# Routing in fewer portions of VectorE over the first shared tiles, and the sixteenth shared tile behind the first turn of sorted rows

## The edit

The eight portions of routing over tiles 0 to 4 become five over tiles 0 to 3 (first logits, then the whole first choice, at tile 0; the whole second choice at tile 1; tile counts and first slots at tile 2; second slots and tile offsets at tile 3), and TensorE finds the ranks at tile 2 in place of 3. The sixteenth shared tile leaves the row of the other fifteen: every engine does it behind the first turn of sorted rows. On TensorE the order becomes down of tile 14, turn(0), up and turn of tile 15, turn(1), down of tile 15, then the experts. Work, shapes and DMAs stay as they were.

```diff
--- before.py
+++ after.py
@@ -679,7 +679,7 @@
                             act.wait_ge(s["logits"], g - 1)
                         nc.scalar.activation(turned_logits[:, g % 2, :], banks[0:E, 6 + g % 2, :], ACT.Copy)\
                             .then_inc(s["lt_sb"], 1)
-                for i in range(NT):
+                def shared(i):
                     act.wait_ge(s["sgate"], i + 1)
                     if i == 0:
                         act.wait_ge(s["logits"], 4)
@@ -713,8 +713,11 @@
                     nc.scalar.activation(ehh[:], banks[:, 5, :].rearrange("p (c k t) -> p c k t", c=2, k=HC),
                                          ACT.Copy).then_inc(s["eht_hi"], 1)
 
-                act.wait_ge(s["sy"], NT)
+                for i in range(NT - 1):
+                    shared(i)
+                act.wait_ge(s["sy"], NT - 1)
                 x_hi(0, 0)
+                shared(NT - 1)
                 with act.Fori(0, NP // 2 - 1) as m:
                     i = 2 * m
                     for par in range(2):
@@ -1034,10 +1037,10 @@
 
                 s_up(0)
                 s_turn(0)
-                for i in range(1, NT):
+                for i in range(1, NT - 1):
                     s_up(i)
                     s_down(i - 1)
-                    if i == 3:
+                    if i == 2:
                         find_ranks()
                     s_turn(i)
                 eh2 = eh[:].rearrange("p e w -> p (e w)")
@@ -1092,8 +1095,12 @@
 
 
 
+                s_down(NT - 2)
+                turn(0)
+                s_up(NT - 1)
+                s_turn(NT - 1)
+                turn(1)
                 s_down(NT - 1)
-                turn(0)
                 pe.wait_ge(split_exp, 2 * (f + 1) * E)
                 pe.wait_ge(s["slots"], 3)
                 regs = {}
@@ -1101,7 +1108,7 @@
                     if p % 2 == 0:
                         four = experts_of(p)
                         regs[p], regs[p + 1] = four[0:2], four[2:4]
-                    if p + 1 < NP:
+                    if 1 <= p < NP - 1:
                         turn(p + 1)
                     up(p, p % 2, regs[p])
                     if p >= 1:
@@ -1444,20 +1451,31 @@
                 nc.vector.memset(sh[:, SF:SC * P], 0.0)
                 nc.vector.memset(pick_bf[:, NT, :], 0.0)
 
-                routing = {0: ((first_logits,), (first_place, "m1")), 1: ((mark_first,), (second_logits,)),
-                           2: ((first_place, "m2"), (mark_both,)), 3: ((count_tiles,), (first_slots,)),
-                           4: ((pick_slots, "oh2", "sl2", slot2), (tile_offsets,)),
-                           6: ((pick_weights,), None)}
+                def first_choice():
+                    first_place("m1")
+                    mark_first()
+                    second_logits()
+
+                def second_choice():
+                    first_place("m2")
+                    mark_both()
+
+                def second_slots():
+                    pick_slots("oh2", "sl2", slot2)
+                    tile_offsets()
+
+                routing = {0: ((first_logits,), (first_choice,)), 1: ((second_choice,), None),
+                           2: ((count_tiles,), (first_slots,)), 3: ((second_slots,), None), 6: ((pick_weights,), None)}
                 for e in range(POOL_PIECES[f], E):
                     n = N_RES + f * E + e
                     routing[expert_split[f][e]] = ((split_piece, n, 0), (split_piece, n, 1))
-                for i in range(NT):
+                def shared(i):
                     dve.wait_ge(s["ssilu"], i + 1)
                     dve.wait_ge(s["sup"], i + 1)
                     if i >= 1:
                         dve.wait_ge(s["sht_ps"], i)
                     nc.vector.tensor_tensor(sh[:, 0:SF], sg[:], banks[:, 4, 0:SF], ALU.mult).then_inc(s["shid"], 1)
-                    if i >= 1:
+                    if 1 <= i < NT - 1:
                         s_out(i - 1)
                     before_lo, after_lo = routing.get(i, (None, None))
                     if before_lo:
@@ -1467,9 +1485,9 @@
                         .then_inc(s["sht_lo"], 1)
                     if after_lo:
                         after_lo[0](*after_lo[1:])
-                s_out(NT - 1)
-
-
+                for i in range(NT - 1):
+                    shared(i)
+                s_out(NT - 2)
                 link(nc.vector.memset(ehid[:], 0.0))
 
                 def x_lo(p, par):
@@ -1495,7 +1513,9 @@
                         .then_inc(s["ey_sb"], 1)
 
                 x_lo(0, 0)
+                shared(NT - 1)
                 x_lo(1, 1)
+                s_out(NT - 1)
 
 
                 dve.wait_ge(s["marks_in"], 16)
```

## What the kernel has to compute

```python
x = L0_attn_x
x = x + 0.5 * _L0_ffn_ref(_layernorm(x), gate_w, shared_wg, shared_wu, shared_wd, exp_wg, exp_wu, exp_wd)
x = x + _L0_attn_ref(_layernorm(x), Wqkv, bqkv, Wo, bo)
x = x + 0.5 * _L0_ffn_ref(_layernorm(x), ...)          # the same weights

def _L0_ffn_ref(...):                                  # T = 2048 tokens, 8 experts, top 2
    scores = jax.nn.sigmoid(xf @ gate_w.T)
    topk_w, topk_idx = jax.lax.top_k(scores, TOP_K)
    topk_w = topk_w / (topk_w.sum(axis=-1, keepdims=True) + 1e-20)
    topk_w = topk_w * SCALE
    shared_out = jax.nn.silu(xf @ shared_wg.T) * (xf @ shared_wu.T) @ shared_wd.T
    h = jax.nn.silu(jnp.einsum('td,efd->etf', xf, exp_wg)) * jnp.einsum('td,efd->etf', xf, exp_wu)
    all_out = jnp.einsum('etf,edf->etd', h, exp_wd)
    picked = all_out[topk_idx, jnp.arange(T)[:, None]]
    routed_out = (topk_w[..., None] * picked).sum(axis=1)
    return (shared_out + routed_out).reshape(B, S, D)
```

## Baseline

| what | us or share |
|---|---|
| median of 3 runs | 671.32 (669.68 to 672.7) |
| time of the profiled execution | 670.17 |
| its span | 668.4 |
| mean granted TensorE clock | 0.881 |
| PE busy | 528.2 us, 79% |
| VectorE (DVE) busy | 411.4 us, 62% |
| ScalarE (ACT) busy | 268.0 us, 40% |
| GpSimd (POOL) busy | 243.2 us, 36% |
| indirect DMAs of sorted rows, L535 (POOL) | 64 issues, 64.7 us, 1010 ns each |
| turns of sorted rows, L1061 | 1% of the chain that ended last |

### One profiled run, no edit

One profiled execution on the slowest core, in us unless ns is written; L12 is line 12 of the kernel. 1 busy time (PEld: TensorE's weight loads), 2 busy tenths in 40 slices (PEclk: granted clock), 3 DMA queues, 4 the chain that ended last, 5 costly groups with the idle time before them and its releaser, 6 DMA issues.

```text
span 668.4 us, 11318 instructions
## 1 busy us (share of the span) xinstructions
PE 528.2 (79%) x3970; PEld 434.5 (65%) x3970; DVE 411.4 (62%) x822; ACT 268.0 (40%) x432; POOL 243.2 (36%) x322
## 2 busy tenths in 40 slices
PE   0889977999944558889989989765889958999930
PEld 0479867999943436645666655433488957999930
DVE  5667763555538896675686776324567643555537
ACT  1753432333324134654565545612563422333310
POOL 0325760444452444343342322300026750444430
PEclk9989996999985757979999989965699986999985
DMA  6583856666426856256157240000113735444239
GB/s 226 173 244 102 244 183 133 206 206 206 159 102 223 106 72 93 43 60 97 35 66 97 44 55 3 2 1 24 52 39 109 220 133 93 127 127 127 79 119 314
DMA packets 63711, 79.26 MB, mean 119 GB/s; under 512 B 16429, under 2 KB 50157, under 8 KB 63661
## 3 DMA queue, kind: packets, MB, share of 16 engines
q1 hardware_dynamic: 54716, 57.79, 38.1%
q0 software_dynamic: 6816, 18.69, 7.7%
q10 hardware_dynamic: 2128, 2.10, 1.0%
HBM read 34.27 MB, written 31.34 MB: 98 GB/s over the span
## 4 chain that ended last, share of the span: by engine, by line
PE 38%; DVE 15%; POOL 5%; DMA 4%; issue 4%; ACT 3%; SPq 1%; DVEq 0%; POOLq 0%; ACTq 0%
PE banks L331 7%; PE banks L333 6%; PE banks L332 6%; PE banks L880 6%; DVE smax L1168 5%; POOL sorted_x L535 5%; PE banks L861 3%; PE banks L830 2%; DVE x L1313 2%; PE banks L1061 2%; DMA eh<-token_y 1%; DVE x L1307 1%; PE banks L1079 1%; PE banks L891 1%; DVE loT L1142 1%
## 5 line engine op out<-in xcount | busy, mean ns | idle before, releaser
L542 POOL DMA_INDIRECT token_y<-ys,goal x78 | 74.8, 959 | 122.0 <-DVE ys L1494 110.4
L1168 DVE TENSOR_REDUCE smax<-banks 128x2 f32<-128x1024 f32 (+2 forms) x80 | 96.3, 1217 | 33.1 <-PE banks L844 32.7
L599 ACT ACTIVATE prob<-banks 128x1024 f32<-128x1024 f32 x80 | 80.2, 1026 | 32.8 <-PE banks L861 32.7
L535 POOL DMA_INDIRECT sorted_x<-xn,slot x64 | 64.7, 1010 | 26.1 <-issue 18.9
L476 POOL TENSOR_SCALAR_AFFINE_SELECT prob<-prob 128x256 f32<-128x256 f32 x96 | 36.7, 406 | 75.7 <-ACT prob L599 75.2
L331 PE MATMUL banks<-eh,exh 128*128 x156 | 56.0, 359 | 0.0
L332 PE MATMUL banks<-el,exh 128*128 x156 | 52.4, 336 | 0.0
L333 PE MATMUL banks<-eh,exl 128*128 x156 | 52.2, 335 | 0.0
L861 PE MATMUL banks<-qst,kst 50*128 50x512 f32 (+3 forms) x256 | 41.1, 381 | 13.3 <-DVE smax L1168 11.8
L331 PE MATMUL banks<-eh,ehh 128*128 x156 | 44.2, 283 | 4.1 <-DVE ehl L1487 4.1
L713 ACT ACTIVATE ehh<-banks 128x512 fp32r<-128x512 f32 x40 | 23.9, 598 | 57.2 <-PE banks L1079 57.2
(11 more groups left out here) (176 smaller groups left out, 1378.8 us busy)
## 6 DMA issues: line engine op xcount, KB each, us to landing
stage<-sorted_x SPq DMA_DIRECT2D x40, 256.0 KB, 2.9
stage<-w_exp SPq DMA_DIRECT2D x16, 608.0 KB, 4.6
sorted_x<-blank SPq DMA_DIRECT2D x1, 5160.0 KB, 20.7
sorted_x<-blank SPq DMA_DIRECT2D x4, 1290.0 KB, 7.7
qst<-hiT SPq DMA_DIRECT2D x32, 128.0 KB, 4.0
kst<-hiT SPq DMA_DIRECT2D x32, 128.0 KB, 6.0
eh<-token_y SPq DMA_DIRECT2D x8, 512.0 KB, 7.3
x<-x_in SPq DMA_DIRECT2D x4, 512.0 KB, 5.7
```

The lines of the kernel that those rows point to most:

```text
L535: pool.indirect_dma_start(out=sorted_x[f], out_offset=bass.IndirectOffsetOnAxis(ap=slot[:, i:i + 1], axis=0), in_=xn[:, i, :], in_offset=N ...
L542: pool.indirect_dma_start(out=token_y, out_offset=bass.IndirectOffsetOnAxis(ap=goal[:, 2 * p + c:2 * p + c + 1], axis=0), in_=ys[p % 2][:, ...
L599: nc.scalar.activation(prob_all[:, (ROW_UNITS * g + u) % NPR, :, :], pair_of("score", g, u), ACT.Exp, scale=HD ** -0.5).then_inc(s["p"], 1)
L1168: nc.vector.tensor_reduce(dst, o, X, ALU.max).then_inc(s["mx"], 1)
```

## Timing with the edit

New time over old: 1.0102, so slower.

The changed kernel took 675.42 us in the median of 13 runs (673.61 to 679.15), the kernel before 669.69 us in the median of 13 (663.26 to 677.23). The ratio is 1.0102, with a 95% interval of 1.0071 to 1.0132: about 6.8 us slower. This ratio and those of the experiments compare only the runs of each kernel that lie within 1.5% of its fastest, which are 6 of 12 for the two kernels whose medians are given as 665.52 and 673.55 us, so that a ratio can differ from that of the two medians.

What follows compares the result with a forecast made beforehand. The prediction took the 64 indirect DMAs to bound both mixtures; -2.4 us for earlier slots and +2.2 us for the moved tile gave -0.2 us in each, about -0.5 us in all: 670.8 us, within 666.8 to 675.0 us.

Steps and rivals of the forecast that it cites:

- 2.4 us gained by earlier slots: Scatter and first turn, each mixture: one shared tile's step fewer ahead of the first slots gains 2.4 us (1.6 to 3.2).
- 2.2 us lost by the moved tile: Between turn(0) and first expert matmul, each mixture: sixteenth tile costs 2.2 us, after part comes back in the experts.
- strongest way to slower: Each mixture: slots only 1.6 us earlier, tile at 1.2 GHz costs 4.7 us; plus 3.1 us each, 677.5 us; slower 0.18.
- the sorted rows set the start of the experts: Ahead of turn(0): indirect DMAs bound both mixtures; TensorE idles 2.10 and 6.52 us for sorted rows, shared tiles off the path.
- 1.5 us at full clock: Moved tile behind turn(0): 3.17 us less the 1.63 us wait it fills adds 1.5 us at the full clock.
- 4.7 us at half: Moved tile behind turn(0): wholly at granted clock 0.50 it would cost 2 x 3.17 - 1.63 = 4.7 us.
- a tile's 3.17 us in the row: Shared tiles on TensorE: one tile's step takes 3.17 us from one product to the next, used as the moved tile's cost.
- the 1.63 us ahead of turn(1): TensorE's wait for the low part ahead of turn(1), 1.63 us, which the moved tile was to fill.
- the clock would be at 1.2 GHz behind the idle: Behind turn(0): the idle ahead of it remains, and the granted clock behind such idle is 0.50.
- nothing changes outside the mixtures: Rest of the kernel: the sum counts only the mixtures, -0.2 us in each, about -0.5 us in all.

Runs made afterwards that it cites:

- the two kernels whose medians are given as 665.52 and 673.55 us: Against the kernel before: new routing, second mixture's second expert split at tile 2, 665.52 us; whole new routing, tile moved in first mixture only, 673.55 us.

## Looking back

### Why no change was forecast and it became 1% slower

The forecast was, in each mixture, 2.4 us gained by earlier slots and 2.2 us lost by the moved tile, so no change.

**The main cause.** The moved tile went out of time in which TensorE waited and into the path between the first turn of sorted rows, turn(0), and the first expert product. The new routing alone took 0.996 of the time before; the move on top of it made that 1.0102, 1.42% or 9.5 us more. The move without the new routing took 1.0086. The traces show where (us; all four are single executions, and "experts" runs from the first expert product to the last high part):

| stretch | before | new routing alone | after | after, TensorE kept busy ahead of turn(0) |
|---|---|---|---|---|
| start to first shared product | 35.3 | 35.0 | 35.1 | 34.9 |
| first mixture: to turn(0) | 66.0 | 64.9 | 63.7 | 65.4 |
| turn(0) to first expert product | 3.0 | 2.6 | 7.4 | 6.1 |
| experts | 86.7 | 84.7 | 84.1 | 86.2 |
| attention | 296.4 | 299.4 | 299.1 | 292.8 |
| second mixture: to turn(0) | 64.4 | 63.6 | 63.7 | 64.3 |
| turn(0) to first expert product | 3.5 | 3.5 | 9.4 | 6.1 |
| experts | 85.8 | 83.7 | 82.8 | 82.5 |
| rest | 27.3 | 27.0 | 28.2 | 27.0 |
| whole span | 668.4 | 664.4 | 673.4 | 665.3 |

Between new routing alone and the whole change lie 9.0 us: 3.0 in the first mixture, 5.0 in the second and 1.2 in the rest. The distance from turn(0) to the first expert product grew by 4.8 and 5.9 us. Of these, 1.2 and 3.3 us went away where matmuls whose result is thrown away kept TensorE busy ahead of turn(0) and its clock at 2.4 GHz. So in the second mixture over half of the added distance is the clock, and in the first most of it is the order of the work. The ratio of the kernel kept busy, 1.0038, does not give the clock's share of the time, since 6.3 of the 8.1 us between its trace and the one after the change lie in attention. The forecast's strongest way to slower, slots only 1.6 us earlier and the tile at its full 4.7 us, is what the second mixture came near to (0.75 and 5.9 us, of which the experts gave some back).

**That the sorted rows set the start of the experts: right for the kernel before, and in part after.** TensorE waited 6.52 us for them in the second mixture before and 6.42 us after, 2.10 and 2.43 us in the first. But the load of these rows also waits until every expert is split. In the first mixture after the change it was issued at 95.85 us, right behind the end of VectorE's last split at 95.71 us. With the tile moved in the first mixture only, and the same routing, it was issued 2.2 us after the last scatter had landed (98.49 to 100.65 us). So the scatters were no longer alone in setting the start. With the new routing and the tile in its row, turn(0) of the first mixture followed the last down product without idle.

**That scatter and first turn start 2.4 us earlier in each mixture: 2.3 and 0.75 us, and the first with some luck.** Counted from the first shared product, turn(0) came 66.0 us behind it before and 63.7 after in the first mixture. In the second it came 64.4 and 63.7, though the first slots were 3.4 us earlier (17.45 to 14.01 us). The forecast followed VectorE and left out GpSimd, which issues the scatter: its second expert split hangs on the silu of shared tile 3, and with more routing ahead of it that tile came later. The split ran from 503.95 to 506.94 us, while the slots were ready at 503.42. With that split put behind tile 2 the scatter started 2.4 us earlier; that the time fell with it is not shown (0.9908, interval 0.986 to 0.9955, against 0.996, interval 0.9922 to 0.9998). In the first mixture, too, GpSimd was still splitting when the slots were written at 50.10 us, until 51.35 us. And the 2.3 us there are the better of two cases: before the change the clock stood at 1.2 GHz for 3.4 us around shared tile 2 (from 44.7 us), and after it did not. In the three other traces with the new routing (with TensorE kept busy, with the second split at tile 2, with the tile moved in the first mixture only) it did, and there the slots came 1.4 us later and turn(0) 65.4 to 67.2 us behind the first shared product.

**What the new routing gave.** The forecast had 4.8 us in all from the earlier start. Routing alone made the two mixtures 6.5 us shorter, but turn(0) came only 1.1 and 0.9 us earlier, and 4.1 us came from the experts, which ran at a granted clock of 1.00 and 0.99 in place of 0.95. Attention took 3.0 us back; by the ratio, 0.996, the whole gain was 2.7 us.

**That the moved tile costs 2.2 us in each mixture, less than its 1.5 us at full clock and 4.7 us at half would average: mis-sized, and the main error.** Beside the same routing with the tile in its row it cost 3.0 and 5.0 us. Two parts of the term failed. First, even at 2.4 GHz the first expert product stood 6.1 us behind turn(0), 3.5 us more than the 2.6 us with the tile in its row, where the forecast had 1.5 us. The forecast took a tile's 3.17 us in the row, where each tile's waits are covered by its neighbour's matmuls. Alone the tile has no neighbour: in the trace with the clock held it takes 3.7 us of matmuls, and 0.67 us of waiting for the product on VectorE and 0.73 us for the low part on top. Only the 1.63 us ahead of turn(1) were there to be filled. At 1.2 GHz, in the second mixture, the distance grew by 5.9 us where the forecast had 4.7 us at most. Second, the forecast took 2.2 us in place of 4.7, because the experts would then run less at the low clock. Against the kernel before they did take 2.6 and 3.1 us less, but 2.0 and 2.1 us of that came with the new routing alone, where nothing is paid for it, and the move added 0.6 and 1.0 us.

**That the clock would be at 1.2 GHz behind the idle: right, and too small in the sum.** In the second mixture after the change it fell at 548.7 us, while TensorE waited for the rows, and was back at 562.3 us; the first expert product stands at 562.5. The forecast took the idle ahead of turn(0) as given, but the tile in its row had filled part of it. With the new routing and the tile in its row TensorE waited 0 and 3.15 us for turn(0); with the tile moved, 2.43 and 6.42 us. With the tile in its row the clock never fell around the turns of the first mixture, and that kernel was the faster one. The Trainium skill says in "TensorE: Matmul & The Clock Gate", section "Why this matters for your kernels", that idle gaps between bursts of matmuls put TensorE back to the slower clock; the traces here agree, with 0.50 granted from 549 us on in the idle of 6.42 us.

**That nothing changes outside the mixtures: a term put at nothing.** Beside the trace before, that of the changed kernel is 5.0 us longer (6.8 us by the ratio), and only 1.5 us of that lie in the mixtures (0.5 us shorter in the first, 2.1 longer in the second); attention is 2.7 us longer and the rest 0.9 us. Attention was 298.7 to 299.5 us in the traces with routing alone, with the move alone, with the second split at tile 2 and with the tile moved in the first mixture only. Routing alone has the longer attention too, and that kernel is still faster than before. So attention is a part of the distance to the kernel before, but not what parts the changed kernel from routing alone.

**What stays open.** Why attention took 296.4 us before, some 299 us in most changed kernels and 292.8 us with the added matmuls was not found out; its granted clock was 0.82, 0.81 and 0.84. Routing alone at 0.996 and the move alone at 1.0086 multiply to 1.0046, and both together measured 1.0102. Each interval is some 0.4% to either side, so part of the gap may be chance. The idle ahead of turn(0), which the routing shortens only while the tile stays in its row, would explain it, but no run held that idle fixed with the tile in its row. Nor is the length of the idle all that decides how long the clock stays low: behind 2.10 us of idle in the first mixture before it stood at 1.2 GHz from 102.7 to 112.9 us, and behind 3.15 us in the second mixture with routing alone only from 549.3 to 556.1 us.

### What to carry to other kernels

Work that fills a wait costs no time, and it also shortens the idle in which the clock can fall: before moving it behind the wait, look whether it leaves an idle TensorE in front of it, and cost it alone, with its own waits, at the clock that the rows behind the idle show. Here the tile took 5.1 us alone at 2.4 GHz (3.7 us of matmuls and 1.4 us of waits), against 3.17 us in its row. When one engine's result comes earlier, look at the engine that uses it: what else it has in its queue, and what that hangs on. Matmuls whose result is thrown away can hold the clock in such a wait: 36 of them brought the first expert product of the second mixture 2.6 us nearer to the first shared product (73.06 to 70.42 us behind it), though turn(0) came 0.6 us later. Compare traces by stage before a ratio is put down to the stage that was changed; here most of that kernel's gain lay in attention.

### What was not expected of the hardware

In the first mixture after the change the granted clock fell at 98.1 us, though the single idle stretches of TensorE around it were 1.94 us (ahead of 95.06) and 2.43 us (ahead of 98.83), and the second had not ended yet. The stretches of the trace after (busy time of PE, PEld, DVE, ACT, POOL, then the granted clock and the DMAs):

```profile
97.00:99.00 2.00, 0.17 (x1) 0.18 (x2) 0.40 (x1) 0.00 (x0) 0.00 (x0) 0.78 1.02 252
99.00:101.00 2.00, 2.00 (x9) 2.00 (x10) 0.26 (x1) 0.60 (x1) 0.00 (x0) 0.50 1.30 21
101.00:103.00 2.00, 1.65 (x9) 1.36 (x7) 0.69 (x2) 0.47 (x1) 0.00 (x0) 0.86 0.83 226
```

A routing operation of VectorE that takes 0.29 us elsewhere took five times that while GpSimd split an expert. In the second mixture after the change GpSimd's two halves ran from 493.18 us for 3.09 us, the second of them from 494.73 to 496.27 us. VectorE's rows at that time:

```profile
494.95 1.48 DVE L1373 SCALAR_TENSOR_TENSOR r_c<-r_c,cst 128x128 f32<-128x128 f32 x1
496.46 0.29 DVE L1374 TENSOR_REDUCE r_i<-r_c 128x16 f32<-128x128 f32 x1
```

The Trainium skill states in "SBUF — State Buffer", section "SBUF: two separate sides", that VectorE and GpSimd share one pair of ports as an exclusive lock, and that a VectorE operation with two inputs in SBUF that comes second to a GpSimd operation reading SBUF is blocked for the whole of it. The row of 1.48 us has two such inputs (`r_c` and `cst`), started within GpSimd's second half and ended 0.16 us behind it, which agrees.
